# Logits' matmuls that read all 32 rows of their row group instead of 9

### Which function is being tuned?

```python
# x: (16, 512, 128) float32; 16 heads of 8 channels
x = x + 0.5 * ffn(layernorm(x))           # 128x128, MXFP4-rounded operands, plus bias
x = x + attention(layernorm(x))
x = x + 0.5 * ffn(layernorm(x))
# attention
logits = einsum('bhqd,bhkd->bhqk', q, k) * 8 ** -0.5    # the contraction is over 8 channels
logits = where(causal_mask, -finfo.max, logits)
attn = softmax(logits)                                  # exp(l - max) / sum
out = einsum('bhqk,bhkd->bhqd', attn, v)
```

### What does the change do?

Both kinds of logits' matmuls slice `rows(j, ROW)`, with ROW = 32, where they sliced `rows(j, ROWS)`, with ROWS = 9. The partitions added hold zeros in `q_stack` and `k_stack`. Outputs, column counts and the number and order of the instructions are the same.

```diff
@@ step "products"
-                            r = rows(j0 + m, ROWS)
+                            r = rows(j0 + m, ROW)
                             mm(halves[m][:, o * width:(o + 1) * width].rearrange("p (i t) -> p i t", t=P),
                                q_stack[r, i, g, :], k_stack[r, keys.start:keys.stop, g, :], start=(o == 0))
@@ step "scores"
                     j, groups, keys, width = unit(i, u)
-                    r = rows(j, ROWS)
+                    r = rows(j, ROW)
                     if u == 0:
                         pe.wait_ge(max_rows[i], 16)
```

### Where does the old version spend its time?

How to read it: one execution, slowest core, us unless ns; L and a number is a source line. 1 busy time by engine, 2 the same in 40 slices (tenths; PEclk the granted TensorE clock), 3 DMA queues, 4 the chain that set the end, 5 groups by cost and what they waited for, 6 DMA issues and landing times.

```text
span 288.4 us, 5726 instructions; the slowest of 8 cores (284.0 to 288.4 us)
## 1 busy us (share of the span) xinstructions
PE 251.0 (87%) x2093; PEld 204.5 (71%) x2093; DVE 97.6 (34%) x272; ACT 87.9 (30%) x175; POOL 38.0 (13%) x79
## 2 busy tenths in 40 slices
PE   0115999999999999999999999999999999999632
PEld 0004875989887687988899985648887798998411
DVE  1699565220025744300000204654626300000263
ACT  3433312375432132323323330025241133243100
POOL 3533011122100000000000110022101001010410
PEclk9999875596569855555555555555555555555555
DMA  1300000000000000000000000000000010000001
GB/s 37 100 2 1 3 0 3 0 1 2 0 2 2 1 2 2 4 2 1 2 0 2 0 2 0 0 3 0 2 3 1 1 40 11 0 2 0 0 0 30
DMA packets 3690, 1.93 MB, mean 7 GB/s; under 512 B 624, under 2 KB 3664, under 8 KB 3664
## 3 DMA queue, kind: packets, MB, share of 16 engines
q1 hardware_dynamic: 3376, 1.57, 1.9%
q10 hardware_dynamic: 288, 0.00, 0.1%
HBM read 0.92 MB, written 0.52 MB: 5 GB/s over the span
## 4 chain that ended last, share of the span: by engine, by line
PE 84%; DVE 5%; issue 4%; DMA 3%; ACT 1%; POOL 1%; POOLq 0%; SPq 0%; DVEq 0%; ACTq 0%
PE bank L826 60%; PE top L826 20%; DMA bias<-L_ffn_bias 3%; PE bank L958 2%; PE bank L965 1%; PE bank L873 1%; PE bank L922 1%; DVE series L691 1%; PE bank L854 0%; DVE neg_max L803 0%; POOL rstd L510 0%; DVE scaled L764 0%; ACT xqT L549 0%; DVE normed L732 0%; DVE amax L743 0%
## 5 line engine op out<-in xcount | busy, mean ns | idle before, releaser
L826 PE MATMUL bank<-q_stack,k_stack 9*128 9x128 f32 x640 | 109.1, 425 | 0.0
L826 PEld LDWEIGHTS bank<-q_stack,k_stack 9*128 9x128 f32 x640 | 99.7, 311 | 7.2 <-issue 7.0
L803 DVE TENSOR_REDUCE neg_max<-top 128x2 f32<-128x768 f32 (+3 forms) x44 | 48.4, 1126 | 113.3 <-PE top L826 113.3
L624 ACT ACTIVATE probs<-bank 128x512 f32<-128x512 f32 (+1 forms) x88 | 49.0, 559 | 91.2 <-PE bank L826 90.1
L826 PE MATMUL top<-k_stack,q_stack 9*128 9x128 f32 (+3 forms) x256 | 64.5, 704 | 0.9 <-ACT q_stack L549 0.5
L542 POOL TENSOR_SCALAR_AFFINE_SELECT probs<-probs 128x512 f32<-128x512 f32 (+2 forms) x22 | 19.0, 862 | 168.7 <-ACT probs L624 168.6
L826 PE MATMUL bank<-probs,values 128*32 128x128 f32 x640 | 36.6, 399 | 0.0
L826 PEld LDWEIGHTS top<-k_stack,q_stack 9*128 9x128 f32 x256 | 28.2, 272 | 6.0 <-issue 5.8
L826 PEld LDWEIGHTS top<-later 32*128 32x128 bf16 x256 | 18.1, 129 | 17.5 <-issue 15.0
L826 PEld LDWEIGHTS bank<-probs,values 128*32 128x32 f32 x640 | 25.4, 158 | 6.1 <-issue 4.0
L826 PE MATMUL bank<-zT,wide_wT 128*128 128x128 f32 x128 | 25.1, 379 | 0.5 <-ACT zT L549 0.5
(11 more groups left out here) (104 smaller groups left out, 155.0 us busy)
## 6 DMA issues: line engine op xcount, KB each, us to landing
x_in<-L_attn_x SPq DMA_DIRECT2D x3, 128.0 KB, 5.7
out<-x_in SPq DMA_DIRECT2D x3, 128.0 KB, 1.8
x_in<-L_attn_x SPq DMA_DIRECT2D x2, 64.0 KB, 5.5
q_stack<-max_T SPq DMA_DIRECT2D x8, 8.0 KB
out<-x_in SPq DMA_DIRECT2D x2, 64.0 KB, 1.5
w_nat<-L_ffn_weight SPq DMA_DIRECT2D x1, 64.0 KB, 4.7
bias<-L_ffn_bias SPq DMA_DIRECT2D x1, 64.0 KB, 7.3
w_nat<-L_attn_Wq SPq DMA_DIRECT2D x1, 64.0 KB, 4.9
```

The source lines that it names most:

```text
L624: nc.scalar.activation(probs[:, slot % SLOTS, j * width:(j + 1) * width], bank_of(step, n)[:, 0:width], ACT.Exp, scale=SCALE).then_inc(don ...
L803: V.tensor_reduce(neg_max[:, i, j:j + BANKS_EACH, groups.start:groups.stop], by_bank[:, :, 0:len(groups) * width].rearrange("p b (g k) -> ...
L826: return nc.tensor.matmul(out, lhsT, rhs, start=start, stop=True, skip_group_check=True)
```

### How long did it take before?

| | |
|---|---|
| median of 2 runs | 289.21 us (288.53 to 289.9) |
| the profiled execution | 290.02 us, span 288.4 us on its slowest core |
| spans of the 8 cores | 284.0 to 288.4 us, mean granted clock 0.599 to 0.618 |
| TensorE matmuls busy | 251.0 us (87%) |
| VectorE, ScalarE, GpSimd busy | 97.6, 87.9, 38.0 us |
| chain that ended last | TensorE 84%, VectorE 5%, issue 4%, DMA 3% |
| `scores` matmuls (`bank<-q_stack,k_stack`, 9 rows) | 109.1 us busy, 640 |
| `products` matmuls (`top<-k_stack,q_stack`, 9 rows) | 64.5 us busy, 256 |
| 50 to 100 us | TensorE busy 49.9 us, granted clock 0.74 |
| 100 to 200 us | TensorE busy 99.7 us, granted clock 0.50 |
| 200 to 280 us | TensorE busy 73.0 us, granted clock 0.50 |

### What did the forecast say?

The prediction took TensorE, at a granted clock of 0.50, to bound the kernel. From 289 us at most 81 + 11 = 92 us could go, leaving 197; about two thirds of that, 64 us, gave 225 us, range 196 to 290.

### What happened to the run time?

Run time went down by 18.5%.

The kernel with the change took 235.77 us (median of 2 runs, 235.16 to 236.39) against 289.21 us: a ratio of 0.815, with a 95% interval of 0.803 to 0.828. That is 53.4 us less.

A forecast was written before the change was run, and what follows sets the result against it.

The forecast's parts named there:

- TensorE bounds the kernel: From 120 to 160 us TensorE is busy all 40.00 us, other engines 13 at most; only its cycles or clock matter.
- More rows cost no cycle: In the logits' matmuls, reading more partitions side by side adds no column, instruction or wait, and should cost no cycle.
- The clock follows how much of the array works: In the trace the granted clock follows rows used, not busy time; 32 rows, 3.6 times as many, should raise it.
- All of attention at the high clock would be 197 us: At most 81 us gained from 100 to 280 us, and 11 us before that: 289 - 92 = 197 us.
- about two thirds of that gain: A single row group fills only a quarter of the array, so 64 us of the 92 us was taken: 225 us.
- The rise that the forecast read at 84 us: In the trace before, the clock rises to 0.94 at about 84 us, after 4 us of matmuls over 128 rows.
- The other side: 32 rows, a quarter of the array, are too little to raise the clock: 289 us; chance of within 2% 0.27.

### Why was the prediction right, and which term was off?

The main cause of the measured 53.4 us: with 32 rows in the logits' matmuls TensorE is granted 2.4 GHz for more of the kernel, and attention is bound by TensorE. The mean granted clock went from 0.605 to 0.782 on the slowest core, and one stretch of the same 390 matmul instructions, from the first scores of tile 3 to the transposes that end tile 2, took 24.10 us at 1.00 where it had taken 44.46 at 0.50. With 9, 16, 24 and 32 rows the kernel took about 290, 289, 276 and 236 us, and with the scores over all 128 partitions and the products over 32 (a changed computation) the clock stayed high until 199 us or later on all cores.

- *TensorE bounds the kernel, so only its cycles or its clock can move the time.* Right. VectorE and ScalarE kept their busy times (97.6 and 96.8 us; 87.9 and 86.3), and the gain is TensorE's: 251.0 us busy before, 199.5 after.
- *More rows cost no cycle.* Right for 9 against 32: 24 scores' instructions take 2.26 us at the high clock and 4.11 at the low one, with 9 rows and with 32. It did not hold for 128 rows, at 2.94 us.
- *The clock follows how much of the array works, not how busy TensorE is.* Right in its direction. In the kernel before TensorE was busy for 40.00 of 40.00 us at 0.50. The Trainium skill has another reading in "TensorE: Matmul & The Clock Gate", section "What's actually happening": that the granted clock is set by how busy TensorE has been recently. If busy means the busy time of the profile, the change would have moved nothing; the trace of before disagrees with that, and the runs with 16, 24 and 32 rows, busy for 87, 86 and 85% of the time, disagree more plainly. Here the number of rows read belongs to what is called busy, even though the rows that were added hold only zeros.
- *All of attention at the high clock would be 197 us, and about two thirds of that gain, 64 us, will come: 225 us.* This term was mis-sized: 53.4 of the 92 us came, which is 58%; 64 us is 70% of them, and two thirds would be 61. The share was a guess with no row behind it, so that the forecast came within 11 us is in part luck, and its range, from 196 to 290 us, took in nearly every outcome from the whole gain to none. The forecast thought of the clock as something that 32 rows earn in a given stretch. The runs showed a state that lasts. Where the high clock is found, 32-row scores with `pv` between them keep it (24.10 us at 1.00). Where the low one is found, they stay low: with 32 rows in the scores alone, that stretch took 44.46 us at 0.50 and the kernel 288.4 us. A burst of 24 matmuls over all 128 rows put ahead of it brought 19 us at the high clock and a kernel of 280.8 us, for all its 7 us.
- *Where the rest stayed.* On seven of the eight cores the clock was lost between 132 and 144 us, in or right behind a run of 18 scores without `pv` among them, and on the eighth in the next such run. On the slowest core it was at 0.50 from there to the end. The rise that the forecast read at 84 us came behind a block of 32 matmul instructions over all 128 rows, those that make the second batch's queries; that is the last such block (at 71.42 us in the kernel after). The `pv` matmuls read 128 rows too, and with them between 9-row scores the clock stayed at 0.50.
- *The other side, that a quarter of the array is too little to raise the clock.* True in one place only. For scores with `pv` between them 32 rows were not enough to raise the clock, but they were enough to hold it. And 32-row products among transposes over 128 rows and `pv` did raise it: with the products alone changed it came back on all eight cores between 157 and 175 us, with 9 rows in the same part on three, for about 3 us.

The parts don't add. With 32 rows in the products alone the kernel took 263 to 268 us, a gain of 22 to 27 us, with them in the scores alone 288.4, a gain of 1.5 us, and both together gain 53.4. The 20.4 us of the stretch of 390 instructions come only with both. With either kind alone the clock was lost ahead of it, in a stretch where products and scores alternate; with both it was held through that, and the scores with `pv` kept it from there on. Ahead of the stretch both gain 23.5 us, the products alone 9.9 and the scores alone 0.5. Behind it the products alone gain 11.0 us and both 9.6.

Open: what exactly is counted, and why the last 8 of the 32 rows bring 40 us and the 15 from 9 to 24 bring 13. Nor was it tried whether 9-row scores would hold a high clock behind the burst. Cores that differ by 29 us (206.1 to 234.8) with the same instructions, and another core ahead of the rest in the second execution, suggest that where the loss falls is in part chance.

### What carries over to other kernels?

Where TensorE is busy without a pause and its granted clock is at the low level, look at how many rows its matmuls read; a contraction over few channels in a row group that is padded with zeros anyway can read the whole group, here at no cost in cycles. Judge such a change as a whole and in program order, since the clock is a state that is kept or lost: find the place in the timeline where it falls, see what ran just ahead, and don't expect parts that keep it in different places to show their worth alone. Matmuls over all 128 rows that have to be done anyway may be worth having ahead of a long stretch of narrow ones: an added burst of them paid for itself here, but moving existing ones was not tried.

### What did the runs show of the hardware that was not expected?

- The granted clock has memory. The same instructions of TensorE, back to back, 32-row scores with `pv` between them, ran at 1.00 or at 0.50 by the clock at their start: 24 scores in 2.26 us behind the burst and in 4.11 us without it.
- Rows of zeros count: the rows from 9 to 31 hold nothing but zeros, and reading them raised the mean clock from 0.605 to 0.782 and more.
- Scores over 128 rows took 2.94 us for 24 where those over 9 or 32 rows took 2.26, all at 1.00 and with the same columns; from 9 to 32 rows the reading was free, to 128 it was not.
